# Attention b of a fused block in another order: score sets, products with V, projections, sums of squares and spreads of norms

## What was changed

```diff
 for _g in range(NG - 1):
-    STEPS_B += [f"b_s{3 * _g + 3}", f"b_av{2 * _g}", f"b_y{2 * _g}"] + ([f"b_ss{_g - 1}"] if _g else []) + [f"b_s{3 * _g + 4}"]
-    STEPS_B += ([f"b_qk{_g + 2}"] if _g + 2 < NG else []) + [f"b_av{2 * _g + 1}", f"b_y{2 * _g + 1}"] + ([f"b_rT{_g - 1}"] if _g else [])
-    STEPS_B += [f"b_s{3 * _g + 5}"] + ([f"b_rb{2 * _g - 2}", f"b_rb{2 * _g - 1}"] if _g else [])
-STEPS_B += ["b_av6", "b_y6", "b_ss2", "b_av7", "b_y7", "b_rT2", "b_ss3", "b_wo0", "b_wo1", "b_rb4", "b_wo2", "b_rb5", "b_wo3"]
+    STEPS_B += [f"b_s{3 * _g + 3}", f"b_av{2 * _g}", f"b_y{2 * _g}"] + ([f"b_ss{_g - 1}"] if _g else []) + ([f"b_rb{2 * _g - 4}", f"b_rb{2 * _g - 3}"] if _g > 1 else [])
+    STEPS_B += [f"b_s{3 * _g + 4}", f"b_av{2 * _g + 1}", f"b_y{2 * _g + 1}"] + ([f"b_rT{_g - 1}"] if _g else []) + ([f"b_qk{_g + 2}"] if _g + 2 < NG else [])
+    STEPS_B += [f"b_s{3 * _g + 5}"]
+STEPS_B += ["b_av6", "b_y6", "b_ss2", "b_rb2", "b_rb3", "b_av7", "b_y7", "b_rT2", "b_ss3", "b_wo0", "b_wo1", "b_rb4", "b_wo2", "b_rb5", "b_wo3"]
 STEPS_B += ["b_rT3", "b_wo4", "b_wo5", "b_rb6", "b_rb7", "b_wo6", "b_wo7", "b_out", "b_outT"]
...
                 for u in range(GB):
-                    for i in (n - 2, n - 1, n):
-                        dve.wait_ge(drained(f"b_s{i}_{u}"), k.done(f"b_s{i}_{u}"))
+                    dve.wait_ge(drained(f"b_s{n}_{u}"), k.done(f"b_s{n}_{u}"))
                     d = diagonals(GB * g + u)
                     stt(d, d, 1.0, m, ALU.add, ALU.mult).then_inc(k.gives("b_diag"), 1)
```

## What the kernel has to compute

```python
x = x + attn_a(layernorm(x))
x = x + ffn(layernorm(x))              # 8 experts, top 2
x = x + attn_b(layernorm(x))
x = x + ffn(layernorm(x))

def attn_b(h):                         # 16 heads, 16 features, 64 channels of V per head
    q, k, v = heads(h @ Wq.T), heads(h @ Wk.T), heads(h @ Wv.T)
    qf, kf = taylor_exp(q), taylor_exp(k)        # 1, x, x*x: their product is 1 + s + s*s/2 of scaled s = q.k
    A = tril(einsum('bhnd,bhmd->bhnm', qf, kf))
    y = einsum('bhnm,bhme->bhne', A, v)
    y = y * rsqrt(mean(y * y, axis=-1) + 1e-5) * g_weight
    return merge_heads(y) @ Wo.T
```

## The kernel as it stood

| what | value |
|---|---|
| median of 3 runs | 776.04 us (775.98 to 776.58) |
| profiled execution, its own time | 779.57 us |
| profiled execution, span | 777.8 us |
| PE busy | 629.8 us (81%), 3812 instructions |
| DVE busy | 415.2 us (53%) |
| ACT busy | 268.9 us (35%) |
| POOL busy | 237.1 us (30%) |
| mean granted TensorE clock | 0.873 of full speed |

### One profiled run, no edit

One profiled execution on the slowest core, in us unless ns is written; L12 is line 12 of the kernel. 1 busy time (PEld: TensorE's weight loads), 2 busy tenths in 40 slices (PEclk: granted clock), 3 DMA queues, 4 the chain that ended last, 5 costly groups with the idle time before them and its releaser, 6 DMA issues. The chain is left out here.

```text
span 777.8 us, 11667 instructions
## 1 busy us (share of the span) xinstructions
PE 629.8 (81%) x3812; PEld 457.5 (59%) x3812; DVE 415.2 (53%) x1064; ACT 268.9 (35%) x620; POOL 237.1 (30%) x203
## 2 busy tenths in 40 slices
PE   3566897798888898895797479879888979989597
PEld 2345695565555655563586458657555556656286
DVE  7896774444447434365683567454344643445431
ACT  2302320455342545422321132125553145544032
POOL 5263184002143003242266226510022500214213
PEclk9686899779899789997999579975989996999879
DMA  6000000000000000010001000000000000000000
GB/s 221 0 1 1 1 1 1 1 0 2 1 1 0 1 1 1 1 28 1 1 1 28 6 1 1 1 0 1 2 1 1 2 1 1 1 1 1 17 0 14
DMA packets 5605, 6.73 MB, mean 9 GB/s; under 512 B 664, under 2 KB 4768, under 8 KB 5280
## 3 DMA queue, kind: packets, MB, share of 16 engines
q1 hardware_dynamic: 5536, 5.86, 2.3%
HBM read 4.81 MB, written 1.05 MB: 8 GB/s over the span
## 5 line engine op out<-in xcount | busy, mean ns | idle before, releaser
L589 POOL TENSOR_TENSOR x<-x,big 128x512 f32<-128x512 f32 x60 | 80.9, 1348 | 317.1 <-DVE x L1247 187.9
L673 ACT ACTIVATE hbuf<-bank,cols 128x512 f32<-128x512 f32 x128 | 87.5, 694 | 139.6 <-PE bank L760 139.4
L886 PE MATMUL bank<-w,hbuf 128*128 128x128 f32 x1024 | 129.4, 280 | 3.2 <-DVE big L1256 3.2
L886 PEld LDWEIGHTS bank<-w,hbuf 128*128 128x128 f32 x1024 | 123.3, 194 | 14.0 <-issue 12.2
L1256 DVE TENSOR_TENSOR big<-bank,gate 128x512 f32<-128x512 f32 x64 | 44.0, 688 | 84.6 <-PE bank L886 84.6
L758 PE MATMUL bank<-fxh,w1h 128*128 128x512 f32 x128 | 67.1, 524 | 1.5 <-ACT hbuf L673 1.4
L941 PE MATMUL bank<-big 128*64 128x512 f32 (+3 forms) x384 | 62.7, 471 | 0.0
L926 PE MATMUL bank<-bigr 32*128 32x128 f32 (+3 forms) x512 | 37.8, 396 | 24.9 <-ACT pbuf L714 7.1
L594 POOL TENSOR_TENSOR rr<-ssv,mhalf 128x16 f32<-128x16 f32 x16 | 46.6, 2910 | 37.0 <-DVE ssv L1312 36.8
L711 ACT ACTIVATE big<-bank 128x512 f32<-128x512 f32 (+1 forms) x96 | 45.2, 546 | 34.3 <-PE bank L926 34.3
L759 PE MATMUL bank<-fxl,w1h 128*128 128x512 f32 x128 | 55.2, 432 | 0.0
(11 more groups left out here) (213 smaller groups left out, 1166.0 us busy)
## 6 DMA issues: line engine op xcount, KB each, us to landing
x<-in_x SPq DMA_DIRECT2D x4, 256.0 KB, 3.3
big<-in_w1L SPq DMA_DIRECT2D x1, 1024.0 KB, 6.5
w<-in_w2L SPq DMA_DIRECT2D x1, 1024.0 KB, 10.8
result<-xout SPq DMA_DIRECT2D x4, 256.0 KB, 2.3
big<-in_WbvT SPq DMA_DIRECT2D x1, 512.0 KB
wbo<-in_WboT SPq DMA_DIRECT2D x1, 512.0 KB
wa_all<-in_WaT SPq DMA_DIRECT2D x1, 320.0 KB, 3.9
big<-in_WbqkT SPq DMA_DIRECT2D x1, 256.0 KB
```

The lines of the kernel that those rows point to most:

```text
L589: pool.tensor_tensor(y[:, :, :], x[:, :, :], part[n % 2], ALU.add).then_inc(k.gives("f_acc"), 1)
L673: act.activation(hbuf[:, i % HBUF, :], bank_of(use)[:, :], ACT.Relu, bias=b1c[:, i:i + 1]).then_inc(drained(use), 1)
L886: ins = mm(bank_of(use)[:, cs(c)], hbuf[:, i % HBUF, cs(c)], w2[:, i, :], start=(i == 2 * n), stop=(i > 2 * n))
```

## Forecast, written ahead of the run

The prediction took TensorE, 81% busy, to set the pace in attention b, with its idle time deciding. It summed -13.5 + 7 + 10 + 4 - 4 = +3.5 us and predicted 779 us, between 768 and 789 us.

## On the chip

The edit cost 0.54% of the run time.

The changed kernel takes 782.18 us, median of 20 runs, against 777.54 us of the kernel before, also of 20: the ratio is 1.0054, 95% interval 1.0029 to 1.0078, slower by 4.6 us. Forecast were 779 us between 768 and 789 us.

A forecast was written before the change was run, and what follows sets the result against it.

The forecast's parts named there:

- The waits of the spreads and of the projections for ScalarE's evictions go, 13.5 us: Attention b: spreads' waits for a bank just filled with scores, 11.2 us, and the projections' same waits, 2.3 us, go.
- The wait of a score set behind two spreads stays, 6.6 us: Attention b, once per pass at b_s10: a spread pair still stands just ahead of a score set, so 6.6 us stay.
- Two score sets that follow each other at a second place, 7 us more: Attention b, each pass: two places instead of one; the earlier one cost 7.1 us, the second adds about 7 us.
- A score set right behind the projections, 10 us: Attention b: b_s5 and b_s8 wait for the banks they refill, 0.5 and 2 us, over four passes 10 us.
- The product with V behind the last score set, 4 us: Attention b: b_av6 follows b_s11 without spreads between and waits for masking, about 1 us per pass, 4 us.
- The tail wins 4 us: Tail of attention b: two spreads and their multiplications are done earlier, some 4 us gained.
- FFN tiles hide most of the new gaps, 767 us: Attention b: FFN tiles, 1 to 2 us each, hide most of 21 us; 767 us; chance of over 0.2% faster 0.34.
- so the sum is one of waits: Four passes of attention b: only the order changes, no arithmetic is added or dropped, so only waits count; +3.5 us.

## Review

### Why the forecast time was right and its sum was not

The forecast was 3.5 us more, 779 us, for a measured 782.2 us against 777.5 us. The direction was right, and so was the place: the loss comes from where TensorE stands idle in attention b. But the time came out near because errors cancelled, and through a cause that the forecast did not have.

**Main cause.** The projections of q and k now stand right ahead of the score set that refills their PSUM banks, and the first product with V of the tail right behind the last score set. TensorE idles at these places, and its clock falls from 2.4 to 1.2 GHz around them: in the profiled executions (786.6 us, the slowest of 20, against 779.6 us) the four passes of attention b spent 122 us at 1.2 GHz against 98 us before, and 7.8 of their 9.3 us of extra length are busy time of the same matmuls. With the projections alone moved the kernel took 787.1 us, ratio 1.0060; with everything but the projections moved, 767.5 us, ratio 0.9846. With 44 useless matmuls in the waits of the score sets behind the projections the changed kernel took 769.8 us, with 28 more ahead of that product with V 765.0 us, 2.2% less than with none of them. Added work cannot win time back unless the idle time costs more than itself, and the clock is what it costs: with 0.24 us for each added matmul, idle and added time together are an estimated 52.9 and 52.8 us in these two, against 52.1 us idle without them, while the busy time of the kernel's own matmuls in the passes goes from 392.5 to 380.5 and 372.6 us. With all 72, the passes have 50 us less at 1.2 GHz, 35 us of it in the stretches at the filled places. Not all of the time at 1.2 GHz belongs to the two places: they hold 28 us of it, 13.5 us went where the spreads had waited, and some 10 us came where the order did not change. How the 4.6 us of the medians divide between the two places isn't settled, as they don't add up: putting back either the projections or the last two spreads alone wins more than the whole loss. The change also holds VectorE's single wait for three; alone it took 775.5 us, ratio 0.9942 (0.9913 to 0.9972), for a reason that stays open, and if that is real, the new order by itself costs about 1.1%.

The steps of the sum, one by one:

- *The waits of the spreads and of the projections for ScalarE's evictions go, 13.5 us.* Right, all of it.
- *The wait of a score set behind two spreads stays, 6.6 us.* Wrong; 1.5 us stayed with the spreads moved, 6.8 us with the projections moved alone. In the first pass of the kernel before, the two multiplications that empty the spreads' banks began at 203.27 us, right behind four maskings on VectorE (2.50 us); in the new place, at 213.50 us, no masking stood ahead of them.
- *Two score sets that follow each other at a second place, 7 us more.* Wrong in sign: 7.1 us at one place per pass became 4.4 us at two. With the projections back in their old place the waits were 14.2 us, just as the step had it; with the projections alone moved they were 3.5 us at the one place. So it was worked out without the next step's effect on it: the set ahead of such a pair now waits itself, and in the meantime ScalarE can finish what it has (that this is why is argued, not shown).
- *A score set right behind the projections, 10 us.* Undersized: 14.4 us more (1.0 to 15.4). The reason given, ScalarE's copies queued behind the copy of the norms, held at the second of the two places in the second pass (3.08 us of waiting) but not in the first pass, where the copy of q came 0.97 us after ScalarE had fallen idle and the 1.66 us are the bare drain of two banks.
- *The product with V behind the last score set, 4 us.* Undersized: 8.8 us, 3.5 us at a time in the first of each two passes. In the first pass the masking that the product needs ended 4.3 us behind the last score set in the kernel before (219.72 to 224.02 us) and 4.4 us behind it in the changed one (221.06 to 225.49 us), as ScalarE copied the norms and served an FFN tile before it emptied those banks, and only one FFN tile, 0.9 us, lies between now.
- *The tail wins 4 us.* Not seen: its waits for multiplied pairs are 2.2 us in both kernels, those for the norms fell from 1.7 to 1.4 us.
- *FFN tiles hide most of the new gaps, 767 us* (the rival). It did not come: 15.4 and 8.8 us of waiting stand in the new gaps. Its figure doesn't follow from its terms either: the 13.5 us and the tail's 4 us in full give some 758 us, so 767 us leaves 8 to 9 of the 21 us unhidden.

As a sum of waits this makes 1.9 us, where 3.5 us were forecast; that it came so near is luck, as two terms were too high by 14.8 us together, three too low by 13.2 us, and the clock stood in none. The step that failed stands ahead of the terms: "so the sum is one of waits". Waits summed to 28.2 us before, 30.1 us in the changed kernel and 27.8 us with the projections put back, but the four passes took 435.3, 444.6 and 427.5 us. The mean clock of the runs, 0.877 (of the 23 runs of the kernel before beside the experiments), 0.869 and 0.890, follows the order of the three times. The unit price can be read from the changed kernel alone, whose 20 runs went from 774.8 us at clock 0.882 to 786.6 us at 0.860, 0.54 us for each 0.001: for the 0.008 between 0.877 and 0.869 that is about 4 us of the 4.6, an estimate from those runs.

The granted clock was 0.51 and 0.53 in the 7 us around the two new places of the first pass and 1.00 between them. The Trainium skill, "TensorE: Matmul & The Clock Gate", Part 1 on the clock gate, says that the throttled state is the default and activity releases it; these figures agree with that. At the first place the clock fell behind one wait of 1.56 us, for a bank of the ring that score sets and projections share. The Trainium skill, on the same page in the section "A second HAM failure mode: psum-queue depth-cycling", tells of a kernel that idles briefly and often between groups of matmuls as it cycles through PSUM banks, and loses throughput to the clock that goes down and up; the case here is of that kind.

### What to carry to other kernels

Where TensorE is the bottleneck and its clock moves, don't stop at the sum of its waits: look at its busy time for the same matmuls and at the granted clock by stretch, since two orders with nearly the same idle time in the passes (52.1 and 50.0 us) differed by 2% here. A user of a PSUM bank should not stand right behind the step that filled it, nor a consumer right behind the last of its inputs, where the engine's order of work is fixed. To learn whether a wait matters through the clock, put useless matmuls into it: if the kernel gets faster, it does, and real work of another phase would then belong there (not tried here).

### What the runs showed of the hardware

- The clock fell from 2.4 to 1.2 GHz behind short waits: in the changed kernel after one of 1.56 us (1.00 at 181 to 182 us, 0.50 at 183 to 184 us), and it was down for 7 us.
- Added TensorE work made a TensorE-bound kernel faster: 72 matmuls of 0.24 us, about 17 us, brought it from 782.2 to 765.0 us.
- The same wait doesn't always bring the clock down. Ahead of the score set that follows another one, in the first pass, TensorE waited 2.31 us both in the kernel before and in the one with the projections put back; the eight matmuls behind it then took 0.74 us in the first and 1.23 us in the second, which was faster as a whole. This also bounds what one trace can say: one and the same kernel varied by 10 us and 0.020 of clock from run to run.
- One execution of the kernel with 72 added matmuls took 1204 us, with a granted clock of 1.000 in its record; it is left out of the ratio, and nothing here explains it.
